# A selective-scan and mixture-of-experts kernel: zero as every scan's initial value, the carried state added by GpSimd, and the softmax moved behind the first phase

**Profile.** How to read it: one execution, slowest core, us unless ns; L and a number is a source line. 1 busy time by engine, 2 the same in 40 slices (tenths; PEclk the granted TensorE clock), 3 DMA queues, 4 the chain that set the end, 5 groups by cost and what they waited for, 6 DMA issues and landing times. The chain is left out here.

```text
span 5050.4 us, 78864 instructions
## 1 busy us (share of the span) xinstructions
PE 4431.1 (88%) x24734; PEld 2656.0 (53%) x24734; DVE 3935.7 (78%) x4983; ACT 3420.4 (68%) x5548; POOL 3802.7 (75%) x1388
## 2 busy tenths in 40 slices
PE   7999999999999999999999999999961599999990
PEld 3555555555555555555555555555541366666660
DVE  3899999989999998999999989989969434433325
ACT  4888888888888888888888888888850133232225
POOL 2888888888888888888888888888840277776753
PEclk9999999999999999999999999999985799999995
DMA  1111111221111111121111111121120133333327
GB/s 59 52 60 52 52 60 52 64 65 60 52 60 52 60 52 52 64 73 53 53 58 52 61 52 61 62 66 52 60 58 0 55 82 79 70 74 72 72 55 270
DMA packets 148372, 322.41 MB, mean 64 GB/s; under 512 B 36776, under 2 KB 109676, under 8 KB 127132
## 3 DMA queue, kind: packets, MB, share of 16 engines
q1 hardware_dynamic: 114716, 266.34, 16.0%
q0 software_dynamic: 28672, 34.69, 4.1%
q10 hardware_dynamic: 4608, 16.78, 0.8%
HBM read 246.28 MB, written 71.47 MB: 63 GB/s over the span
## 5 line engine op out<-in xcount | busy, mean ns | idle before, releaser
L962 POOL TENSOR_TENSOR sb_h<-sb_dtu,sb_b_row 128x2048 f32<-128x2048 f32 x512 | 2319.6, 4543 | 526.0 <-PE hT_ps L430 439.0
L817 DVE TENSOR_TENSOR_SCAN sb_h<-da_ps,sb_state,sb_h 128x512 f32<-128x512 f32 x1536 | 1896.9, 1267 | 41.8 <-ACT da_ps L650 36.8
L650 ACT ACTIVATE da_ps<-sb_dt,sb_a_neg 128x512 f32<-128x512 f32 x2050 | 1416.3, 692 | 308.8 <-DVE sb_h L817 294.8
L430 PEld LDWEIGHTS hT_ps<-sb_ident,sb_h 128*128 128x128 f32 x8208 | 930.1, 142 | 958.1 <-issue 599.2
L430 PE MATMUL hT_ps<-sb_ident,sb_h 128*128 128x128 f32 x8208 | 1222.8, 281 | 86.8 <-ACT sb_chT L660 36.6
L833 DVE SCALAR_TENSOR_TENSOR sb_yT<-hT_ps,sb_cT,sb_yT 128x512 f32<-128x512 f32 x1026 | 753.6, 734 | 207.8 <-PE hT_ps L430 194.7
L660 ACT ACTIVATE sb_chT<-hT_ps,sb_cT 128x512 f32<-128x512 f32 x1026 | 702.8, 685 | 192.5 <-PE hT_ps L430 185.1
L817 DVE TENSOR_TENSOR_SCAN sb_h<-da_ps,sb_h 128x512 f32<-128x512 f32 x512 | 604.0, 1208 | 54.5 <-ACT da_ps L650 45.5
L440 PE MATMUL sum_ps<-sb_chT,sb_ident 64*64 64x512 f32 x4104 | 588.5, 643 | 62.5 <-ACT sb_chT L660 58.3
L364 PE MATMUL f_ps<-sb_u,sb_conv_d 128*128 128x512 f32 x1088 | 536.3, 593 | 0.0
L1562 POOL DMA_INDIRECT rows_x<-sb_give,sb_idx x128 | 414.8, 3240 | 71.0 <-issue 41.6
(11 more groups left out here) (172 smaller groups left out, 5301.4 us busy)
## 6 DMA issues: line engine op xcount, KB each, us to landing
sb_b_row<-b_rows SPq DMA_DIRECT2D x130, 1024.0 KB, 4.7
sb_w<-in_W SPq DMA_DIRECT2D x32, 1024.0 KB, 7.0
rows_table<-sb_row SPq DMA_DIRECT2D x33, 544.0 KB
sb_xT<-in_xT SPq DMA_DIRECT2D x34, 512.0 KB, 4.4
sb_xk<-in_x SPq DMA_DIRECT2D x33, 512.0 KB, 4.3
rows_x<-sb_xk SPq DMA_DIRECT2D x33, 512.0 KB
sb_x_f<-rows_x SPq DMA_DIRECT2D x32, 512.0 KB, 4.9
out<-sb_out_f ACTq DMA_DIRECT2D x32, 512.0 KB, 5.0
```

What stands on the lines that cost most here:

```text
L430: t = pe.transpose(hT_ps[:, 0 if q in ON_ACT else 1, m * P:(m + 1) * P], h[:, slot, m, q * P:(q + 1) * P], ident[:])
L650: act.activation(da_ps[:, m % 2, :], dt[:, slot, m, :], ACT.Exp, scale=a_neg[:, m, n:n + 1]).then_inc(decayed.sem, 1)
L817: dve.tensor_tensor_scan(h[:, n % 4, m, :], da_ps[:, m % 2, :], h[:, n % 4, m, :], before, ALU.mult, ALU.add).then_inc(scanned.sem, 1)
L962: pool.tensor_tensor(h[:, n % 4], dtu[:, slot], b_row[:, n // GN % 2, n % GN, :].unsqueeze(1).to_broadcast([P, M, CH]), ALU.mult).then_inc ...
```

**Old kernel.**

| what | value |
|---|---|
| three runs | 5038.15, 5057.52, 5056.04 us |
| median | 5056.04 us |
| the profiled execution's own time | 5052.23 us |
| its span | 5050.4 us |
| granted TensorE clock, mean | 0.948 of full speed |
| TensorE busy | 4431.1 us, 88% |
| VectorE busy | 3935.7 us, 78% |
| GpSimd busy | 3802.7 us, 75% |
| ScalarE busy | 3420.4 us, 68% |

**Computes.**

```python
u, z = jnp.split(x @ W_in, 2, axis=-1)
uc = silu(causal_depthwise_conv(u, conv_w, conv_b))
dt_r, Bm, Cm = jnp.split(uc @ W_x, [DT_RANK, DT_RANK + D_STATE], axis=-1)
dt = softplus(dt_r @ W_dt + b_dt)
dA = exp(dt[..., None] * A); dBu = (dt * uc)[..., None] * Bm[:, :, None, :]
h_t = dA_t * h_before + dBu_t          # for each channel and state, along the tokens
y_t = einsum('bdn,bn->bd', h_t, C_t)
x1 = layernorm(x + ((y + uc * D_param) * silu(z)) @ W_out)

xn = x1 / sqrt(mean(x1 * x1) + EPS) * norm_weight
logits = xn @ router_weight.T + router_bias
probs = softmax(logits)
_, idx = top_k(logits.T, 1024)         # 16 experts
y = fc2(gelu(fc1(xn[idx])))
gates = take_along_axis(probs.T, idx, axis=1)
output = scatter_add(y * gates); output /= sum of a token's gates, where it was taken
out = layernorm(x1 + output)
```

**Change tried.** Every scan now has 0 for its initial value. What the initial value did is done in another way: for each chunk GpSimd forms the exponents of the next chunk's first column for all 16 states (`first_exponents`), ScalarE takes their exponential (`first_decays`), VectorE multiplies them by the states in two halves (`hand`), and GpSimd adds the product to the first column of each drive, right behind it (`join`); in the first chunk of a sequence no join is made. The scan then waits for the join where it waited for the drive.

The softmax leaves the first phase. The table that the experts gather from holds the normalized rows x1 and one more column, the token's scale; the router's product is taken of x1, and VectorE multiplies the logits by the scale as it adds the bias. In the second phase TensorE transposes the logits back during the search, the exponentials and the shares of each token are made for all tokens at once, the shares are gathered by each expert in rows of 16, and VectorE multiplies the gathered rows by their scale (`scale_rows`). The tables that place the small work between the steps are new.

```diff
@@ -15,16 +15,15 @@
 
 
 
-PE_AT = dict(x=(0.0, 0.3, 0.3, 0.6), c=1.6, dt=(1.6, 2.0, 2.3, 3.0), under=(1.0, 1.3), y=(2.6, 3.0, 3.6, 4.3),
-             out=(4.3, 5.3, 5.6, 5.6), u=(6.0, 6.0, 6.0, 6.3, 6.6, 7.0, 7.0, 7.3), conv=(7.6, 8.0, 8.3, 8.6, 8.6,
-             9.0, 9.3, 9.6, 10.0, 10.3, 10.6, 10.6, 11.0, 11.0, 11.3, 11.6), xn=(12.0, 12.0), route=12.3,
-             logits=14.6, z=(12.6, 12.6, 13.0, 13.0, 13.3, 13.6, 14.0, 14.3), skip=(14.6, 14.6))
-ACT_AT = dict(sum=(0.6, 1.0), x=1.0, c=1.6, dt=(1.8, 2.3, 2.6, 3.3), exp=(3.0, 3.3, 4.6, 5.6), ln=5.8, halo=0.8,
-              u=(6.3, 6.6, 7.0, 7.6), conv=(9.6, 10.3, 11.3, 11.8), silu=12.6, x1=(6.8, 6.8, 7.3, 9.0), row=(7.6,
-              9.6, 10.6, 11.0), xn=(12.0, 12.3), z=(12.8, 13.3, 13.8, 14.6), skip=(14.6, 14.8), exps=13.8,
-              logits=15.8, probs=15.3)
-DVE_AT = dict(gate=(2.6, 3.3, 4.0, 4.0), add=(5.6, 6.0), norm=6.0, logits=12.6, probs=14.0)
-POOL_AT = dict(dt=(10, 10, 11, 12, 13, 15), root=8)
+PE_AT = dict(x=(0.0, 0.3, 0.3, 0.6), c=3.0, dt=(1.6, 2.0, 2.6, 3.3), under=(1.0, 1.3), y=(2.0, 3.0, 3.6, 3.6),
+             out=(4.3, 4.6, 5.3, 5.6), u=(6.0, 6.0, 6.0, 6.3, 6.6, 6.6, 7.3, 8.6), conv=(7.0, 7.6, 8.0, 8.3, 8.6,
+             9.0, 9.3, 9.6, 9.6, 10.0, 10.3, 11.3, 11.3, 11.6, 12.0, 12.3), xn=(12.3, 12.3), route=12.3,
+             logits=15.6, z=(13.0, 13.3, 13.3, 13.6, 14.0, 14.3, 15.0, 15.3), skip=(14.6, 15.3))
+ACT_AT = dict(first=13.3, sum=(0.3, 0.8), x=1.6, c=3.0, dt=(1.8, 2.3, 2.8, 3.3), exp=(2.8, 3.3, 4.3, 4.6), ln=5.3,
+              halo=0.6, u=(6.3, 6.6, 6.8, 8.6), conv=(8.3, 10.3, 11.3, 12.3), silu=12.8, x1=(9.0, 9.3, 10.0, 11.3),
+              xn=(12.3, 12.6), z=(13.6, 13.8, 14.6, 15.3), skip=(14.8, 15.6), logits=15.6)
+DVE_AT = dict(hand=(14.0, 2.3), gate=(2.6, 3.3, 3.6, 3.6), add=(5.6, 5.6), norm=5.6, logits=13.0)
+POOL_AT = dict(dt=(8, 9, 10, 11, 13, 15), root=9)
 
 
...
@@ -157,24 +156,22 @@
         b_row = sb("b_row", [P, 2, GN, CH])
         h = sb("h", [P, 4, M, CH])
         state = sb("state", [P, N, M])
+        first_da = sb("first_da", [P, N, M])
+        hand_on = sb("hand_on", [P, N, M])
...
@@ -200,6 +197,9 @@
         d_made, d_read = signal("d_made", M), signal("d_read", M)
         e_made, ln_made = signal("e_made", M), signal("ln_made")
         dt_ops = signal("dt_ops", 6)
+        first_dt, first_decay = signal("first_dt", 1, 0, -1), signal("first_decay", 1, 0, -1)
+        handed, joined = signal("handed", 2), sem("joined")
+        handed.credit = 1
...
@@ -230,6 +229,11 @@
 
         def step(c, n):
             return c * N + n
+
+        def joins(c, n):
+
+            starts = c.base // SEQ + 1
+            return Count(c.reg, c.per * (SEQ - 1) // SEQ * N, (c.base - starts) * N + n + 1).value()
 
...
@@ -283,12 +287,11 @@
 
             def store(c):
                 x1_made.wait_ge(sp, c)
-                sp.dma_start(chunk_rows(d["x1"], c), xk[:]).then_inc(stored.sem, 16)
+                sp.dma_start(chunk_rows(d["x1"], c), row[:, :, 0:D]).then_inc(stored.sem, 16)
+                sp.dma_start(chunk_rows(d["table"], c), row[:]).then_inc(stored.sem, 16)
                 lt_copied.wait_ge(sp, c)
                 sp.dma_start(d["logits"].rearrange("e (c q p) -> c q e p", q=Q, p=P)[c.value()],
                              lgT[:]).then_inc(stored.sem, 16)
-                probs_made.wait_ge(sp, c)
-                sp.dma_start(chunk_rows(d["table"], c), row[:]).then_inc(stored.sem, 16)
 
...
@@ -462,7 +465,7 @@
                     mm.then_inc(o_made.sem, 1)
 
             def turn_xn(c, k):
-                out = bank("xn", c, k, [(xn_made, c, None)])
+                out = bank("xn", c, k, [(x1_made, c, None)])
                 for q in range(Q):
                     t = pe.transpose(out[:, q * P:(q + 1) * P], row[:, q, k * P:(k + 1) * P], ident[:])
...
@@ -650,6 +653,10 @@
                 act.activation(da_ps[:, m % 2, :], dt[:, slot, m, :], ACT.Exp,
                                scale=a_neg[:, m, n:n + 1]).then_inc(decayed.sem, 1)
 
+            def first_decays(f):
+                first_dt.wait_ge(act, f)
+                act.activation(first_da[:], first_da[:], ACT.Exp).then_inc(first_decay.sem, 1)
+
...
@@ -673,28 +680,12 @@
 
             def make_x1(c, q):
                 root_ops.wait_ge(act, c)
-                act.activation(xk[:, q, :], xk[:, q, :], ACT.Identity, scale=scales[:, 0, q:q + 1],
+                act.activation(row[:, q, 0:D], xk[:, q, :], ACT.Identity, scale=scales[:, q:q + 1],
                                bias=shift[:, q:q + 1]).then_inc(x1_made.sem, 1)
-
-            def make_row(c, q):
-                x1_made.wait_ge(act, c, q)
-                act.activation(row[:, q, 0:D], xk[:, q, :], ACT.Copy, scale=scales[:, 1, q:q + 1]).then_inc(xn_made.sem, 1)
 
             def copy_xnT(c, k):
                 t_made.wait_ge(act, c, k)
                 act.activation(xnT[:, k, :], front("xn", k), ACT.Copy, scale=nw_col[:, k:k + 1]).then_inc(t_copied.sem, 1)
-
-            def exp_logits(c):
-                sm_ops.wait_ge(act, c, 0)
-                for q in range(Q):
-                    op = act.activation(lg_e[:, q, :], lg[:, q, :], ACT.Exp, bias=lg_max[:, q:q + 1])
-                op.then_inc(ex_made.sem, 1)
-
...
@@ -751,6 +742,8 @@
                         copy_u(g, m)
                     for m in placed(at, ACT_AT, "exp"):
                         exp_dt(f, m)
+                    if placed(at, ACT_AT, "first"):
...
@@ -796,26 +783,30 @@
                 copy_sum(final, 1, q)
             for q in range(Q):
                 make_x1(final, q)
-            for q in range(Q):
-                make_row(final, q)
             for k in range(KD):
                 copy_xnT(final, k)
-            exp_logits(final)
             copy_lgT(final)
-            make_probs(final)
 
 
         @block.vector
         def _(dve):
             def scan(c, n, j, m):
                 s = step(c, n)
-                if m == 0:
+                if m == 0 and j:
+                    dve.wait_ge(joined, joins(c, n))
+                if m == 0 and not j:
                     driven.wait_ge(dve, s)
-                    carried.wait_ge(dve, s + -N)
                 decayed.wait_ge(dve, s, m)
-                before = 0.0 if j == 0 else state[:, n, m:m + 1]
                 dve.tensor_tensor_scan(h[:, n % 4, m, :], da_ps[:, m % 2, :], h[:, n % 4, m, :],
-                                       before, ALU.mult, ALU.add).then_inc(scanned.sem, 1)
+                                       0.0, ALU.mult, ALU.add).then_inc(scanned.sem, 1)
+
+            def hand(f, half):
+
+                rows = slice(half * N // 2, (half + 1) * N // 2)
+                first_decay.wait_ge(dve, f)
+                carried.wait_ge(dve, step(f + -1, (half + 1) * N // 2 - 1))
+                dve.tensor_tensor(hand_on[:, rows, :], first_da[:, rows, :], state[:, rows, :],
+                                  ALU.mult).then_inc(handed.sem, 1)
 
             def carry(c, n):
...
@@ -856,22 +847,18 @@
 
             def logits(c):
                 l_made.wait_ge(dve, c)
-                dve.tensor_tensor(lg, front("route")[:, 0:Q * E].rearrange("p (q e) -> p q e", q=Q),
-                                  rb_row[:].unsqueeze(1).to_broadcast([P, Q, E]), ALU.add).then_inc(l_read.sem, 1)
-                l_read.wait_ge(dve, c)
-                dve.tensor_reduce(lg_max[:], lg, AX.X, ALU.max, negate=True).then_inc(sm_ops.sem, 1)
-
-            def softmax(c):
-                ex_made.wait_ge(dve, c)
-                dve.tensor_reduce(lg_s[:], lg_e[:], AX.X, ALU.add).then_inc(sm_ops.sem, 1)
-                sm_ops.wait_ge(dve, c, 1)
-                dve.reciprocal(lg_r[:], lg_s[:]).then_inc(sm_ops.sem, 1)
+                for q in range(Q):
+                    op = dve.scalar_tensor_tensor(lg[:, q, :], front("route")[:, q * E:(q + 1) * E], row[:, q, D:D + 1],
+                                                  rb_row[:], ALU.mult, ALU.add)
+                op.then_inc(l_read.sem, 1)
 
...
@@ -916,12 +903,12 @@
                         gate(c, 1 - par, m)
                     for k in placed(at, DVE_AT, "add"):
                         add_residual(c, k)
+                    for half in placed(at, DVE_AT, "hand"):
+                        hand(c if half else c + 1, half)
                     if placed(at, DVE_AT, "norm"):
...
@@ -962,6 +948,13 @@
                 pool.tensor_tensor(h[:, n % 4], dtu[:, slot],
                                    b_row[:, n // GN % 2, n % GN, :].unsqueeze(1).to_broadcast([P, M, CH]),
                                    ALU.mult).then_inc(driven.sem, 1)
+
+            def join(c, n):
+
+                driven.wait_ge(pool, step(c, n))
+                handed.wait_ge(pool, c, 2 * n // N)
+                column = h[:, n % 4, :, 0]
+                pool.tensor_tensor(column, column, hand_on[:, n, :], ALU.add).then_inc(joined, 1)
 
...
@@ -985,10 +978,17 @@
```

(168 more changed lines are left out.)

8 lines of the change are left out of this document (removed).

**Outcome.** Run time went up by 0.76%.

The kernel after takes 5083.98 us (median of 5 runs, 5081.13 to 5090.61); the kernel before took 5040.98 us (median of 5 runs, 5038.15 to 5057.52). The ratio is 1.0076, with a 95% interval of 1.0055 to 1.0098: it is slower, by 43 us. The profiled execution took 5088.33 us, its span is 5086.2 us.

A forecast was written before the change was run, and what follows sets the result against it. No single engine was taken to limit the scan phase (VectorE and TensorE both busy 92%); TensorE bounds the experts. 5056 - 58 + 3 = 5001, said as 5000 us, range 4945 to 5065 us.

The forecast's parts named there:

- the same terms: Whole kernel: 58 us saved over 32 chunks of the scan phase, 3 us added before the first expert.
- leave perhaps 0.2 us more: VectorE, scan phase: softmax pieces that go and two hand products that come save perhaps 0.2 us a chunk.
- The scans' saving: VectorE, scan phase: 1,267 ns fall to 1,208 ns, 59 ns by 1,536 scans, 91 us in all.
- its share at the end: Scan phase: 60% of VectorE's 3 us a chunk counted, 1.8 us, 58 us over 32 chunks.
- GpSimd could take the joins: Scan phase: 16 joins cost GpSimd about 4.2 us a chunk, which its idle time and three-step lead can take.
- The named way to slower: Steps 8 to 15: GpSimd's lead gone, joins delay scans, 2.5 us a chunk, about 5135 us; slower by over 0.5%: 0.13.
- The new schedule is worth little either way: Scan phase: the new schedule of small work was given little worth, faster or slower.
- Scaling the gathered rows hides there: Expert phase: TensorE is busy all of 4200 to 4860 us, VectorE has 414 us free, so row scaling hides.
- The start of the experts: Before the first expert: the late softmax and the row scaling add 3 us or so.

**Why the prediction was wrong.**

It forecast 5000 us, faster; the kernel took 5083.98 us against 5040.98 us, slower. Its sum began at 5056 us, the median of three runs of the kernel before, where five gave 5040.98 us. From that base the same terms give 4985 us, so they were off by 99 us and not by 84.

**The cause.** VectorE makes two products of 128x32 in every chunk to hand the state on, and having them there cost 108 us; by far the most of it is the one at step 14. Both of its factors lie in SBUF, and it stood until GpSimd's operation beside it, 4.5 us long, had ended: 80.5 us over 32 chunks in the trace, each end 0.05 to 0.06 us behind GpSimd's. With both products made by GpSimd, where one takes 0.26 us, and all other work left in its place, the kernel took 4975.5 us, 1.4% less than the kernel before. With one such product a chunk added at step 14 to the kernel before, whose result nobody read, that kernel went from 5041.8 to 5151.1 us.

**The step that failed** was the sentence that the softmax pieces that go and the two products that come "leave perhaps 0.2 us more" of saving a chunk. It priced the products by their size. The second of each chunk took 0.17 us, as such a size would; the first took 2.7 us in the mean. Nothing in the profile before could give that number, since its first phase had no VectorE operation with two SBUF tensors beside GpSimd: scans, sums, gates and residuals all take one operand from PSUM. But GpSimd's 86% of busy time, in pieces of 4.5 us, and two tiles of SBUF in the new operation were enough to ask the question. The Trainium skill's page "SBUF — State Buffer", section "Who interferes with whom", states the rule: "A DVE instruction with two SBUF inputs contends with a GpSimd instruction that reads SBUF", and it calls the pair of ports that the two share an exclusive lock. This case's traces agree: all 64 products that began beside a GpSimd operation of 4.5 us, in the changed kernel and in the one with a product added, ended 0.05 to 0.06 us behind it; and of the changed kernel's 512 reductions of the state, which read one SBUF tensor, 444 began beside a GpSimd operation of 1.9 us or more and took 0.14 to 0.16 us all the same.

**What the stall became.** 80.5 us on VectorE were 108 us at the end. VectorE, idle for 78 of 1,000 us before, had little room to absorb it, and in and behind a stall TensorE idled up to 2.8 us and ScalarE up to 4.6 us. The scan phases of the two traces, with the products on VectorE and on GpSimd, differ by 116 us: 84 us in step 14, where the stalls stand, 20 us in step 3 and most of the rest in steps 12 and 15. Over the phase TensorE was at 1.2 GHz for 263 us, against 154 us with the products on GpSimd. Of these 109 us, 44 us stand right behind the 13 longest stalls and 51 us in step 3, where there was none of it with the products on GpSimd. So the lower clock fits what was lost beyond the stall. But the two kernels with the late softmax and no product at all were also at 1.2 GHz for 31 and 20 us in step 3, and whether the second product, which took 0.17 us just before that step, has a part in it is open: the run moved both products.

**The scans' saving was right, and its share at the end a little too high.** 59 ns a scan were forecast and 1,267 ns became 1,209; 60% of 91 us, 55 us, was to reach the end. Between two kernels that differ in nothing but the initial value, 5016.4 and 4979.8 us, it was 37 us, 40%. That only a part would reach the end, since TensorE and VectorE were both busy 92%, was right.

**GpSimd could take the joins**, as forecast. They cost it 0.20 us each, and the kernel with joins and products on GpSimd took 4975.5 us against 4979.8 us for one without any handing on. The named way to slower, that GpSimd's lead is gone in steps 8 to 15, did not happen. It came near at step 12: there, in the chunks with joins, the drive ended only 0.4 to 0.7 us before its scan began, where the kernel before had 3.6 us, and VectorE waited 2.6 us there in all 32 chunks with the products on GpSimd. That the kernel was slower by over 0.5%, to which the prediction gave a chance of 0.13, came by another way than the one it named.

**"The new schedule is worth little either way" was wrong** in the other direction: late softmax and new tables alone took the kernel from 5041.8 to 5016.4 us, though the scans also began 8 us later in the trace of that kernel. Tables and late softmax were not taken apart.

**"Scaling the gathered rows hides there" was wrong** too, by a small amount. VectorE had the time, but the scaling stands between the gather's landing and TensorE's turning of the rows. TensorE waited 12.1 us in 660 us for it, where it had waited 0.2 us, and an expert took 60.6 us for 59.4. The start of the experts, forecast at 3 us more, came 5.7 us sooner, and the first expert took 6 us less. Probably VectorE no longer stands there for the gathered sums (a wait of up to 26.4 us in the trace before) ahead of listing the second expert's tokens; no run took that order apart.

In sum, by medians: 25 us gained by softmax and tables, 37 us by the initial value, 4 us (within the noise) between no handing and handing on GpSimd, and 108 us lost by the products on VectorE, which gives 5042 - 25 - 37 - 4 + 108 = 5084 us.

**What to carry to other kernels.**

Before a small operation is put on VectorE beside a GpSimd that works in long pieces, count its SBUF tensors: with two, its price is what is left of GpSimd's piece (here 2.7 us in the mean, for 0.17 us of work), and it belongs on GpSimd itself, or at a place where no long piece of GpSimd runs (the product at step 2.3 stood there and took 0.17 us). An operand in PSUM is a third way, which no run here tried on the product. Such a wait stood in no list of waits; the profile shows it as busy time of the operation that stood, so compare minimum and maximum of a line, not its share. And when a transformation is priced, price each helper that it brings, by where it lands and not by its size.

**What the runs showed of the hardware.**

- A VectorE product with both inputs in SBUF that began beside a GpSimd operation of 4.5 us ended 0.05 to 0.06 us after it: 32 of 32 in the changed kernel, 32 of 32 in the kernel before with one product added. Beside an idle GpSimd, or one in a join of 0.20 us, it took 0.17 us (32 of 32).
- GpSimd's small operations were cheap: 0.20 us for 128x4, 0.25 us for 128x32, 0.41 us for 128x64.
- A scan with an initial value from SBUF took 1,267 ns, with a constant 1,209 ns. Of the 1,536 scans that read a tensor in PSUM, a tensor in SBUF and a column of SBUF as initial value, 1,336 began beside a GpSimd operation of 1.9 us or more, and none of the 1,536 took more than 1,285 ns.
- TensorE's clock fell from 2.4 to 1.2 GHz behind the 13 longest stalls of the changed kernel, in the one shown after 2.49 us of idle time; behind the 1.43 us stall shown it stayed at 2.4 GHz. In the kernel before with one product added it stayed at 2.4 GHz for at least 8 us behind every product, also where TensorE had idled about 2.1 us.
